# The output finish of a graph-attention layer moved into the rounds of its edge stage

### What is the reference?

```python
h = relu(layernorm(x))                     # x already holds the first layer's update
q, k, v = h @ Wq.T, h @ Wk.T, h @ Wv.T
scores = sum(q[dst] * k[src], axis=1) / sqrt(128)
e = exp(clip(scores - segment_max(scores, dst)[dst], -50, 50))
alpha = e / (segment_sum(e, dst)[dst] + 1e-9)
agg = segment_sum(v[src] * alpha[:, None], dst)
out = x + relu(agg @ Wp.T + bp + h)        # the output finish
```

### What was edited?

The finish is cut into 25 pairs of tiles instead of ten chunks of five. Pair p is finished in round 7 + p of the 31 rounds of four groups, in the round's third group; pair 24 comes after the last group. In that third group TensorE makes the pair's sums and projections between the two halves of the scores. The bias addition moves from GpSimd to VectorE, the tiles joined with `h` stay in PSUM, and there is one `h` buffer and one output buffer instead of two. The stage at the end and its semaphores are gone. A row `due_row` is made from the groups' window starts; it selects the general path if a pair would be finished before its nodes are complete. ScalarE's and VectorE's loops over the groups now have four groups to a pass instead of two.

```diff
+OUT_START = 7
...
+    ROUNDS = G // RING
+    PN = PAIR * NT
+    LOOP_PAIRS = ROUNDS - OUT_START
+    assert LOOP_PAIRS <= PAIRS and RING == 4
...
+        spare3 = work[:, J * P + 4 * J * W:]
+        out_sumT = spare3[:, 0:2 * PN].rearrange("p (s n) -> p s n", n=PN)
+        h_in = spare3[0:NT, 2 * PN:2 * PN + PAIR * D].rearrange("p (t d) -> p t d", d=D)
+        y = spare3[0:NT, 2 * PN + PAIR * D:2 * PN + 2 * PAIR * D].rearrange("p (t d) -> p t d", d=D)
...
+        bias_ps = pA[0:NT, 1, 3 * WS:3 * WS + D]
+        out_ps = pD[0:NT, 1, D:D + PAIR * D].rearrange("p (t d) -> p t d", d=D)
+        out_sum_ps = pD[0:NT, 1, D + PAIR * D:D + PAIR * D + PAIR]
...
+            def load_h(n, pair):
+                wait_if(sp, h_joined, n)
+                sp.dma_start(h_in, h_table_t[:, bass.ds(pair * PAIR, PAIR), :]).then_inc(h_in_loaded, 16)
+
+            def store_y(n, pair):
+                sp.wait_ge(y_ready, n + 1)
+                sp.dma_start(out_t[:, bass.ds(pair * PAIR, PAIR), :], y).then_inc(out_stored, 16)
+
+            def source_round(k):
+                for i in range(RING):
+                    load_sources(group_sources(k * RING + i), i, [(gathered[i], k * GATHER)])
...
+            with sp.Fori(1, OUT_START) as k:
+                source_round(k)
+            sp.wait_ge(h2_stored, 16 * CHUNKS)
+            load_h(0, 0)
+            source_round(OUT_START)
+            with sp.Fori(OUT_START + 1, ROUNDS - 1) as k:
+                source_round(k)
+                store_y(k - (OUT_START + 1), k - (OUT_START + 1))
+                load_h(k - OUT_START, k - OUT_START)
...
+            for pair in range(LOOP_PAIRS - 2, PAIRS - 1):
+                store_y(pair, pair)
+                load_h(pair + 1, pair + 1)
+            store_y(PAIRS - 1, PAIRS - 1)
...
-            def add_bias(slot, c, loads):
-                pool.wait_ge(h_in_loaded[slot], loads)
-                pool.tensor_tensor(h_in[slot], h_in[slot], bp_rep[:, :].unsqueeze(1).to_broadcast([NT, CT, P]),
-                                   ALU.add).then_inc(bias_added, 1)
-
-            for i in range(2):
-                add_bias(i, i, 16)
-            with pool.Fori(1, CHUNKS // 2) as k:
-                for i in range(2):
-                    add_bias(i, k * 2 + i, (k + 1) * 16)
...
+            def project_out(n):
+                pe.wait_ge(out_sums_copied, n + 1)
+
+                wait_if(pe, y_ready, n)
+                for t in range(PAIR):
+                    pe.matmul(out_sum_ps[:, t:t + 1], out_sumT[:, 1, t * NT:(t + 1) * NT], ones[:, 0:1],
+                              start=True, stop=True)
+                for t in range(PAIR):
+                    mm = pe.matmul(out_ps[:, t, :], out_sumT[:, 0, t * NT:(t + 1) * NT], Wvp[:, :],
+                                   start=True, stop=True)
+                mm.then_inc(out_mm, 1)
+
+            def scores(slot, base, n, m, lag, out_pair=None):
 
                 pe.wait_ge(rowsT_ready, m * 4 + 4)
                 wait_if(pe, probs_ready, n - lag + 1)
                 for j in range(J):
+                    if j == J // 2 and out_pair is not None:
+                        pe.wait_ge(agg_added, n - 1)
+                        project_out(out_pair)
                     mm = pe.matmul(scores_ps[slot][:, j, :], rowsT[:, j, :], QK[:, bass.ds(base, W)],
                                    start=True, stop=True)
                 mm.then_inc(scores_ready, 1)
...
+            def aggregate(rows_slot, n, tiles, out_pairs=0):
...
                     wait_if(pe, agg_added, n)
+                    wait_if(pe, y_ready, out_pairs)
...
+            def ring_round(k, first=False, last=False, pair=None):
+                for i in range(RING):
+                    edge_step(i, k * RING + i, (k + (2 if i == RING - 1 else 1)) * GATHER, first=first and i == 0,
+                              last=last and i == RING - 1, out_pair=pair if i == 2 else None)
+
             turn_rows(0, GATHER, 0, (0, 1, 2, 3))
-            for g in range(RING):
-                edge_step(g, g, (2 if g == RING - 1 else 1) * GATHER, first=(g == 0))
-            with pe.Fori(1, G // RING - 1) as k:
-                for i in range(RING):
-                    edge_step(i, k * RING + i, (k + (2 if i == RING - 1 else 1)) * GATHER)
-            for i in range(RING):
-                edge_step(i, G - RING + i, G // RING * GATHER, last=(i == RING - 1))
+            ring_round(0, first=True)
+            with pe.Fori(1, OUT_START) as k:
+                ring_round(k)
+            ring_round(OUT_START, pair=0)
+            with pe.Fori(OUT_START + 1, ROUNDS - 1) as k:
+                ring_round(k, pair=k - OUT_START)
+            ring_round(ROUNDS - 1, last=True, pair=LOOP_PAIRS - 1)
             aggregate((G - 1) % RING, G - 1, ALL)
+            for pair in range(LOOP_PAIRS, PAIRS):
+                project_out(pair)
...
+            def copy_out_sums(n, pair, added):
+                act.wait_ge(agg_added, added)
+                act.wait_ge(norm_added, added)
+
+                wait_if(act, out_mm, n)
+                act.activation(out_sumT, sums_norms[:, :, bass.ds(pair * PN, PN)], ACT.Copy).then_inc(out_sums_copied, 1)
+
+            def ring_round(k, pair=None, first=False, last=False):
+                for i in range(RING):
+                    g = k * RING + i
+                    if not (last and i == RING - 1):
+                        copy_rowsT(g + 1, g + 1)
+                        make_unmask(1 - i % 2, g + 1)
+                    exps(i % 2, g, 2)
+                    if i == 1 and pair is not None:
+                        copy_out_sums(pair, pair, k * RING)
...
+            dve.tensor_tensor(due_row[:, :], due_row[:, :], pD[0:1, 1, 0:G], ALU.is_gt).then_inc(due_made, 1)
             dve.wait_ge(prep, 9)
+            dve.wait_ge(due_made, 2)
+            dve.scalar_tensor_tensor(out=span_row[:, :], in0=due_row[:, :], scalar=float(W), in1=span_row[:, :],
+                                     op0=ALU.mult, op1=ALU.max).then_inc(due_made, 1)
...
+            def finish(n, pair):
+
+                dve.wait_ge(h_in_loaded, (n + 1) * 16)
+                dve.tensor_tensor(h_in, h_in, bias_ps.unsqueeze(1).to_broadcast([NT, PAIR, D]), ALU.add) \
+                    .then_inc(bias_added, 1)
+                dve.wait_ge(out_mm, n + 1)
+                dve.tensor_scalar(inverse[:, :], out_sum_ps, 1e-9, None, ALU.add).then_inc(out_sum_bounded, 1)
+                dve.wait_ge(out_sum_bounded, n + 1)
+                dve.reciprocal(inverse[:, :], inverse[:, :]).then_inc(out_sum_inverted, 1)
+                dve.wait_ge(out_sum_inverted, n + 1)
+                dve.wait_ge(bias_added, n + 1)
+                for t in range(PAIR):
+                    j = dve.scalar_tensor_tensor(out=out_ps[:, t, :], in0=out_ps[:, t, :], scalar=inverse[:, t:t + 1],
+                                                 in1=h_in[:, t, :], op0=ALU.mult, op1=ALU.add)
+                j.then_inc(h_joined, 1)
+                dve.wait_ge(h_joined, n + 1)
+                wait_if(dve, out_stored, n * 16)
+                dve.scalar_tensor_tensor(out=y, in0=out_ps, scalar=0.0, in1=X[:, bass.ds(pair * PAIR, PAIR), :],
+                                         op0=ALU.max, op1=ALU.add).then_inc(y_ready, 1)
+
+            def edge_step(i, g, first=False, last=False, pair=None):
+                if pair is not None:
+                    finish(pair, pair)
```

More of the change, by code:

```diff
@@ L119, in build @@
         span_row = sb("span_row", [1, G])
+        due_row = sb("due_row", [1, G])
         widest = sb("widest", [1, 1])
@@ L157, in build @@
         drop = sb("drop", [P, W])
-        inverse = sb("inverse", [NT, 2, CT])
+        inverse = sb("inverse", [NT, PAIR])
         rescale = sb("rescale", [P, 2, W])
@@ L314, in build @@
         norm_added = sem("norm_added")
[L315 to L319, removed]
+        due_made = sem("due_made")
+        out_sums_copied = sem("out_sums_copied")
+        out_mm = sem("out_mm")
+        out_sum_bounded = sem("out_sum_bounded")
+        out_sum_inverted = sem("out_sum_inverted")
+        h_in_loaded = sem("h_in_loaded")
         bias_added = sem("bias_added")
-        h_in_loaded = [sem(f"h_in_loaded{i}") for i in range(2)]
-        out_mm = sem("out_mm")
-        y_step = sem("y_step")
+        h_joined = sem("h_joined")
         y_ready = sem("y_ready")
-        out_stored = [sem(f"out_stored{i}") for i in range(2)]
+        out_stored = sem("out_stored")
         GATHER = 16 * J
@@ L395, in load_sources @@
                 sp.dma_start(srcs[:, slot], source).then_inc(srcs_loaded[slot], 16)
+            def load_h(n, pair):
[7 more added lines that the diff above has]
+                    load_sources(group_sources(k * RING + i), i, [(gathered[i], k * GATHER)])
             for g in range(RING):
                 load_sources(group_sources(g), g, [])
-            with sp.Fori(1, G // RING - 1) as k:
-                for i in range(RING):
```

(102 more changed lines are left out.)

### What does the profiler show before the change?

The page is one execution under the profiler, slowest core; times in us unless marked ns, Lnnn a source line. Parts: engine busy times, 40 slices in busy tenths (PEclk is TensorE's granted clock), DMA queues, the critical chain, the costliest instruction groups (busy, mean ns, idle before and its releaser), DMA issues.

```text
span 2634.2 us, 40357 instructions
## 1 busy us (share of the span) xinstructions
PE 2188.8 (83%) x12399; PEld 2061.8 (78%) x12400; DVE 1413.7 (54%) x2295; ACT 632.6 (24%) x1445; POOL 1612.8 (61%) x1676
## 2 busy tenths in 40 slices
PE   1788985478888888888888888888888888888885
PEld 1677773268888888888888888888888888888884
DVE  2699996634444444444444444444444444444443
ACT  0522226322222222222222222222222222222221
POOL 1000006477777777777777777777777777777731
PEclk7799996555555555555555555555555555555555
DMA  7699970122222222222222222222222221222213
GB/s 157 218 337 336 341 286 23 38 54 54 53 52 53 53 53 53 53 53 52 53 53 53 53 53 52 53 53 52 53 53 53 53 53 53 53 53 53 52 32 86
DMA packets 129310, 226.66 MB, mean 86 GB/s; under 512 B 61856, under 2 KB 87621, under 8 KB 129285
## 3 DMA queue, kind: packets, MB, share of 16 engines
q0 software_dynamic: 51584, 105.75, 15.3%
q1 hardware_dynamic: 77701, 120.60, 14.2%
HBM read 219.83 MB, written 6.40 MB: 86 GB/s over the span
## 4 chain that ended last, share of the span: by engine, by line
POOL 51%; issue 23%; PE 12%; DMA 7%; ACT 3%; DVE 2%; SPq 1%; ACTq 0%; DVEq 0%; POOLq 0%
POOL rows L494 51%; PE pB L561 7%; DMA rows<-h_table,srcs 3%; DMA X<-in_x_dram 2%; DMA rows<-h_table 2%; PE pA L680 1%; PE pD L713 1%; PE pA L571 1%; ACT onehot L819 1%; ACT onehot L848 1%; ACT onehot L808 1%; ACT rows L934 0%; PE pD L585 0%; PE pC L579 0%; SPq L357 0%
## 5 line engine op out<-in xcount | busy, mean ns | idle before, releaser
L494 POOL DMA_INDIRECT rows<-h_table,srcs x1612 | 1523.3, 945 | 516.0 <-issue 516.0
L713 PEld LDWEIGHTS pD<-work,rows 128*128 128x128 f32 x3224 | 747.7, 333 | 6.7 <-DVE work L1310 1.3
L713 PE MATMUL pD<-work,rows 128*128 128x56 f32 x3224 | 730.8, 402 | 1.1 <-DVE work L1310 1.1
L680 PE MATMUL pA<-ident,rows 128*128 128x128 f32 x1612 | 462.9, 430 | 258.7 <-DMA rows<-h_table,srcs 255.6
L979 ACT ACTIVATE work<-pA 128x512 f32<-128x512 f32 x496 | 256.6, 517 | 1583.5 <-PE pA L680 1583.5
L680 PEld LDWEIGHTS pA<-ident,rows 128*128 128x128 f32 x1612 | 315.9, 239 | 294.7 <-issue 258.5
L688 PE MATMUL pB<-QK,work 128*128 x1612 | 356.7, 420 | 0.7 <-ACT work L979 0.7
L688 PE MATMUL pC<-QK,work 128*128 x1612 | 356.7, 420 | 0.7 <-ACT work L979 0.7
L688 PEld LDWEIGHTS pB<-QK,work 128*128 128x128 f32 x1612 | 351.3, 333 | 1.1 <-issue 1.1
L688 PEld LDWEIGHTS pC<-QK,work 128*128 128x128 f32 x1612 | 351.3, 333 | 1.1 <-issue 1.1
L464 POOL TENSOR_TENSOR work<-sums_norms,rows 128x625 f32<-128x625 f32 x10 | 14.9, 1490 | 405.2 <-ACT rows L902 404.9
(11 more groups left out here) (151 smaller groups left out, 1572.3 us busy)
## 6 DMA issues: line engine op xcount, KB each, us to landing
rows<-in_edge_attr_dram SPq DMA_DIRECT2D x124, 832.0 KB, 6.3
rows<-h_table,srcs POOLq DMA_INDIRECT x1612
X<-in_x_dram SPq DMA_DIRECT2D x1, 3125.0 KB
h_table<-rows SPq DMA_DIRECT2D x10, 312.5 KB
rows<-h_table SPq DMA_DIRECT2D x10, 312.5 KB
out_dram<-rows SPq DMA_DIRECT2D x10, 312.5 KB
srcs<-in_src_dram SPq DMA_DIRECT2D x124, 6.5 KB, 1.6
QK<-in_dst_dram SPq DMA_DIRECT2D x1, 799.5 KB, 12.8
```

What stands on the lines that cost most here:

```text
L494: pool.indirect_dma_start(out=rows[:, slot, j, :], out_offset=None, in_=h_table, in_offset=bass.IndirectOffsetOnAxis(ap=srcs[:, slot, j:j ...
L680: mm = pe.transpose(pA[:, 0, a * P:(a + 1) * P], rows[:, rows_slot, j, :], ident[:, :])
L713: mm = pe.matmul(agg_ps, rows[:, rows_slot, j, :], probs[:, j, :], start=(j == 0), stop=(j == J - 1))
```

### What were the times without the change?

| what | value |
|---|---|
| time, median of 3 | 2640.01 us (2639.6 to 2641.14) |
| the profiled execution's own time | 2635.95 us |
| its span in the trace | 2634.2 us |
| GpSimd gathers (L494), busy and idle before | 1523.3 us and 516.0 us |
| TensorE busy, whole span | 2188.8 us (83%) |
| VectorE busy, whole span | 1413.7 us (54%) |
| ScalarE busy, whole span | 632.6 us (24%) |
| last aggregate added | 2556.33 us into the span |

### What happened to the run time?

The kernel now needs 2.7% less time.

| | before | changed |
|---|---|---|
| time, median of 4 and 4 runs | 2640.45 us | 2569.81 us (2566.28 to 2570.37) |
| ratio | | 0.9731, 95% interval 0.9718 to 0.9744 |
| the profiled execution's own time | 2635.95 us | 2566.28 us |
| its span | 2634.2 us | 2564.3 us |
| last aggregate added | 2556.33 us | 2556.97 us |

The kernel is 2.7% faster. The two traces place the gain: the spans differ by 69.9 us, the stretches behind the last aggregate by 70.5 us, and everything ahead of it is 0.6 us longer.

The account below looks back on a forecast made before the run. The prediction took GpSimd's gathers to set the edge stage, with the finish alone on the path behind it. 2640 us, less 68 us at the end, plus 1 us for start and last round, gave 2573 us, range 2566 to 2584.

Parts of the forecast that it names:

- the finish, as a stage of its own, stood on the path with its whole length: Behind the last aggregate: the finish runs alone to the program's end, 78 us, all of it on the path.
- the edge stage is paced by GpSimd's gathers and takes the finish in for nothing: Edge stage: GpSimd issues a gather every 1.25 us, TensorE waits for rows, and nothing of the finish reaches GpSimd.
- a round has about 7.6 us of TensorE slack and a finish takes a quarter of it: Rounds of four groups: TensorE waits 1.9 us a group; a pair's eight matmul entries take an estimated 1.9 us.
- the forecast 2.5 us: Rounds: the finish gives VectorE some 2.5 us of work per round, while it is half idle or more.
- the end behind the last aggregate would be 10 us: After the last aggregate: one pair is left, so the end moves from 78 to about 10 us, 68 us less.
- The last pair's own chain: Behind the last group: copy 0.6 us, TensorE 2.0 us, VectorE an estimated 1.6 us, hand-overs about 0.3 us.
- the 5.7 us between the last tile and the end: Program end: the same 5.7 us from last output tile to end as in the kernel before.
- the start and the last round give 1 us back: Start (small operations on the bounds row, one bias copy) and last round: 1 us added to the time.
- The strongest way to the other side: Rounds: finishes delay each of 24 rounds or stretch gathers; at 3.2 us each, 2650 us; chance of slower 0.03.

### Why was the prediction right?

The forecast was 2573 us (2566 to 2584); measured were 2569.81 us.

- That the finish, as a stage of its own, stood on the path with its whole length. Right, and the main cause: behind the last aggregate the kernel before ran 77.9 us, the changed one 7.3 us. Those 70.5 us are the gain (69.9 us between the spans, 70.6 us between the medians).
- That the edge stage is paced by GpSimd's gathers and takes the finish in for nothing. Right. The gathers took 1523.3 us before and 1524.2 us after; TensorE's waits for rows fell from 45.5 to 35.2 us in 400 us. The gathers run for 2014.2 us with 24 finishes in the rounds and for 2014.6 us with 3. With the 24 finishes in the rounds left out, the kernel had a ratio of 0.9738 to the kernel before, where the changed kernel had 0.9731, so the finishes cost nothing that can be measured, against the 41 us (24 times 1.69 us) that their TensorE work alone would cost on the path. And the finish is not cheap by nature: with 21 more of the pairs put behind the last group, in the new form, the kernel took 2703.88 us, 6.48 us a pair.
- That a round has about 7.6 us of TensorE slack and a finish takes a quarter of it, an estimated 1.9 us. Right in kind. The slack is 4 x (16.25 - 14.29) = 7.8 us, from the pitch of 13 gathers and a group in which TensorE waited for nothing; a finish takes 1.69 us of it. Of VectorE it takes 1.8 us (rows of 0.41, 0.16, 0.17, 0.62 and 0.42 us) instead of the forecast 2.5 us. With the finish's matmuls made three times, the gathers kept their pace and the span grew by 6.5 us, all behind the last gather; seven times, the round grew from 65.0 to 69.57 us, GpSimd waited for row buffers and the kernel took 2691.87 us.
- That the end behind the last aggregate would be 10 us. This is the term that was mis-sized, by 2.7 us. The last pair's own chain was put at 4.5 us and took 4.3 us; but the 5.7 us between the last tile and the end were carried over from a store of 312.5 KB, and behind one of 125 KB they were 3.1 us. Both stores move at 82 to 85 GB/s, the one in some 4.0 us, the other in 1.5 us, and this is nearly the whole difference. With 22 pairs behind the last group it was 3.9 us behind a store of 125 KB as well (last tile 2698.15, end 2702.1); its last packets came late, and a packet of the instruction queue lies among them, but that this held them up is not shown.
- That the start and the last round give 1 us back. They gave 0.6 us: the last aggregate was added at 2556.97 instead of 2556.33 us. The start has no part in it, as the first gather was issued at 511.0 instead of 511.3 us.
- The strongest way to the other side was that a finish would delay its round by 3.2 us, through TensorE waiting for the copy, or by more VectorE work stretching the gathers. Neither came. In no round did TensorE wait for the copy; its one wait for it, 0.96 us, is that of the last pair, behind the loop. VectorE did wait for TensorE, 1.2 us in each finish, and paid it from its own idle time. A gather took 944 ns in the median before and after. The Trainium skill, in "SBUF — State Buffer", section "Who interferes with whom", says that VectorE and GpSimd share a pair of SBUF ports, and that a VectorE instruction with at most one input in SBUF, outside the two-port modes, does not contend with GpSimd. The bias addition, the joins and the last operation of the finish each take one of their two tiles from PSUM, and the trace is in line with that rule: the gather means are 945 ns before and 946 ns after.

What stays open: the runs of one kernel differ by up to 4 us. The slowest run of the kernel without finishes in its rounds was profiled, and there the time went into the gathers themselves (1528.4 us busy instead of 1524.2). Why is not known; 4 us are about a seventeenth of the gain.

### What carries over to other kernels?

A stage at the end whose inputs become final one after the other can be cut up and put into the loop that makes them, if another engine paces that loop. The room is read from the loop's own rows: the pitch of the pacing engine less the time of a pass in which the others wait for nothing, times the passes between two insertions, and work beyond it is paid in full once the buffers between the engines are used up. Small pieces with a single buffer were free there, while behind the loop they took 6.48 us each, more than twice the 3.1 us of the old stage; the last piece, behind the loop, costs its own chain and its own store.

### What was not expected of the hardware?

- Matmul groups that follow each other cost less than their rows add up to. Where a pair's sums and projections were made several times in a row, rows of 0.84 us and 1.20 us repeat every 1.69 us: the profile's ends of matmuls are modelled, and they overlap with the starts behind them. Distances between starts are the measure, not sums of busy time.
- A load of 125 KB with rows of 512 bytes, issued just behind a store of the same size, took 4.3 us to land. The Trainium skill, in "DMA: Bandwidth & Descriptors", section "Anatomy of one DMA — SWDGE (gpsimd) path", gives some 2 us fixed and 436 GB/s for GpSimd's DMA; for 125 KB that would be an estimated 2.3 us. This load came from the plain queue behind a store, and it took nearly twice that; the measured figure is the one to use here. The trace of the kernel with 22 pairs behind the last group shows where the time goes, in the stretch in which both move:

```profile
2569.60:2573.00 3.40, 1.31 (x6) 1.01 (x5) 0.00 (x0) 0.62 (x1) 0.00 (x0) 0.50 0.30 75
```

  The store and the load, 250 KB together, move side by side at 75 GB/s, with 0.30 of the DMA engines busy. A store of 125 KB alone moved in 1.5 us at 85 GB/s, with the same share, 0.31. So the load shares its stretch with the store that was issued 0.3 us before it, and in both stretches less than a third of the engines' time is used.
- TensorE's clock stayed at its lower level at full load. Windows of the kernel with each pair's sums and projections made seven times, then of the changed kernel in its first part (us, busy of PE, PEld, DVE, ACT, POOL, granted clock, DMA share, GB/s):

```profile
1200.00:1600.00 400.00, 396.90 (x1864) 384.87 (x1864) 188.92 (x333) 84.63 (x166) 284.90 (x302) 0.50 0.20 53
```

```profile
200.00:300.00 100.00, 90.43 (x1190) 76.23 (x1189) 96.52 (x120) 26.53 (x80) 0.00 (x0) 1.00 0.94 338
```

With TensorE busy in 396.9 of 400 us the granted clock was 0.50, the level of 1.2 GHz, while in the first part 90.4 busy us of 100 had 1.00, the level of 2.4 GHz. The Trainium skill, in "TensorE: Matmul & The Clock Gate", section "Part 1: The HAM clock gate", says that the default is throttled and activity releases it. By that rule one would expect the denser kernel to be released; here it was not, and no run shows why. All prices of the edge stage and of the finish, the 7.8 us of slack among them, hold for the lower level.
